# Attention's first loads and last sums, and the router's first rows, in a new order

## What was changed

In attention's beginning the centre rows of the first two units are loaded first, those of the third ahead of the first gather; the bias product (bv times Wo) moves from before all scores to between the first unit's second and third score quads, on another PSUM bank and out of another scratch tile; VectorE makes `wide` and `bvw` between its first two units' fractions, and the gather waits for `wide`. In its end the last half-sequence's key sums go to `ps_g`, its broadcasts to the four banks of `ps_s`, and its projections to `ps_x` and `ps_v`; the small DMAs of the sums and reciprocals are issued by SyncE instead of GpSimd. In the router the moments are taken in three groups: sequence 0, sequence 1 and the other six; sequence 1 is loaded once sequence 0 has landed, and the large router weight has a semaphore of its own.

```diff
-        bvw = feat[:].rearrange("p f n m -> p (f n m)")[:, 0:PAIRS * P].rearrange("p (j n) -> p j n", j=PAIRS)
+        bvw = prob[2][:].rearrange("p h s -> p (h s)")[:, 0:PAIRS * P].rearrange("p (j n) -> p j n", j=PAIRS)
...
-            sp.dma_start(wo_sb[:], wo.rearrange("(j p) d -> p j d", p=P)).then_inc(pro_in, 16)
-            sp.dma_start(bias_row[:], bo.partition_broadcast(P)).then_inc(pro_in, 16)
-            sp.dma_start(bv_sb[:], bv).then_inc(pro_in, 16)
-            sp.dma_start(tg[:], gate.partition_broadcast(P)).then_inc(pro_in, 16)
-            for n in range(16):
-                sp.dma_start(wcol[8 * n:8 * n + 8, :], wg_feat).then_inc(pro_in, 16)
...
+            load_centres(first)
+            sp.dma_start(tg[:], gate.partition_broadcast(P)).then_inc(tg_in, 16)
+            load_centres(first.plus(1))
+            load_keys(first)
+            sp.wait_ge(pro_dve, 1)
+            load_queries(first)
+            for n in range(16):
+                sp.dma_start(wcol[8 * n:8 * n + 8, :], wg_feat).then_inc(pro_in, 16)
             sp.wait_ge(pro_dve, 2)
-            load_queries(first)
-            load_keys(first)
-            load_centres(first)
-            load_centres(first.plus(1))
-            load_keys(first.plus(1))
-            sp.wait_ge(pro_dve, 6)
             load_z(first)
             load_y(first)
+            sp.dma_start(wo_sb[:], wo.rearrange("(j p) d -> p j d", p=P)).then_inc(pro_in, 16)
+            sp.dma_start(bv_sb[:], bv).then_inc(pro_in, 16)
+            sp.dma_start(bias_row[:], bo.partition_broadcast(P)).then_inc(pro_in, 16)
+            load_keys(first.plus(1))
+            load_centres(first.plus(2))
+            sp.wait_ge(pro_dve, 4)
             relabel(first)
-            load_centres(first.plus(2))
             load_centres(first.plus(3))
...
+            sp.wait_ge(added, (final.r + 1) * 2)
+            for i in range(4):
+                sp.dma_start(sums[32 * i:32 * i + 32, :], acc_s[32 * i:32 * i + 1, :, :]).then_inc(last_in, 16)
+            sp.wait_ge(rec_done, (final.r + 1) * 3)
+            for e in range(2):
+                for part, src in enumerate((rec_hi, rec_lo)):
+                    row = slice(2 * e + part, 2 * e + part + 1)
+                    for a in range(2):
+                        at = 32 * (2 * a + e)
+                        sp.dma_start(recs[row, a].bitcast(F32), src[at:at + 32, :].bitcast(F32)).then_inc(last_in, 16)
             store_rows(final.r - 1)
             load_rows(final.r)
             store_rows(final.r)
...
-            pool.wait_ge(pro_dve, 6)
...
-            gather_sums(final.r)
-            spread_reciprocals(final.r)
             add_bias(final.r)
...
-            act.wait_ge(pro_in, 320)
-            nc.scalar.activation(tg[:], tg[:], ACT.Tanh).then_inc(pro_act, 1)
-            act.wait_ge(pro_dve, 6)
+            act.wait_ge(tg_in, 16)
+            nc.scalar.activation(tg[:], tg[:], ACT.Tanh)
+            act.wait_ge(pro_dve, 1)
...
+                if u.n == 2 and q == 0:
+                    act.wait_ge(pro_pe, 1)
...
-            dve.wait_ge(pro_in, 320)
             dve.wait_ge(pro_pool, 8)
-            nc.vector.tensor_tensor(wide[:], mask.unsqueeze(1).to_broadcast([P, H, 16]), wcol.unsqueeze(2).to_broadcast([P, H, 16]),
-                                    ALU.mult).then_inc(pro_dve, 1)
-            nc.vector.tensor_copy(bvw, bv_sb[:].unsqueeze(2).to_broadcast([P, PAIRS, P])).then_inc(pro_dve, 1)
-            nc.vector.tensor_tensor(pick[:], ident[:, 0, :], ident[:, 1, :], ALU.add)
             nc.vector.tensor_copy(spread[:], sprd)
-            dve.wait_ge(pro_act, 1)
-            dve.wait_ge(pro_pe, 1)
-            nc.vector.tensor_tensor(bias_row[:], ps_g[:, 0, 0:D], bias_row[:], ALU.add).then_inc(pro_dve, 1)
-            dve.wait_ge(pro_dve, 5)
-            nc.vector.tensor_scalar(bias_row[:], bias_row[:], tg[:], None, ALU.mult).then_inc(pro_dve, 1)
+            nc.vector.tensor_tensor(pick[:], ident[:, 0, :], ident[:, 1, :], ALU.add).then_inc(pro_dve, 1)
+            def weights():
+                dve.wait_ge(pro_in, 304)
+                nc.vector.tensor_tensor(wide[:], mask.unsqueeze(1).to_broadcast([P, H, 16]), wcol.unsqueeze(2).to_broadcast([P, H, 16]),
+                                        ALU.mult).then_inc(pro_dve, 1)
+                nc.vector.tensor_copy(bvw, bv_sb[:].unsqueeze(2).to_broadcast([P, PAIRS, P])).then_inc(pro_dve, 1)
+            def bias():
+                dve.wait_ge(logs, 1)
+                dve.wait_ge(pro_pe, 1)
+                nc.vector.tensor_tensor(bias_row[:], ps_x[:, 0:D], bias_row[:], ALU.add).then_inc(pro_dve, 1)
+                dve.wait_ge(pro_dve, 6)
+                nc.vector.tensor_scalar(bias_row[:], bias_row[:], tg[:], None, ALU.mult).then_inc(pro_dve, 1)
...
             clip(first.plus(1))
+            weights()
             for part in range(3):
                 fractions(first.plus(1), part)
             clip(first.plus(2))
+            bias()
...
-                add_rows(final.r - 1, t)
-            for i in range(2):
-                keep_sums(final.r, i)
-            reciprocals(final.r)
+                add_rows(final.r - 1, t, (ps_x, ps_v)[t])
             for i in range(4):
-                normalize(final.r, 1, i)
+                dve.wait_ge(bc_done, final.r * 4 + (i + 1))
+                at = acc[1][:, 2 * i:2 * i + 2, :]
+                nc.vector.tensor_tensor(at, ps_s[i // 2][:, i % 2, :].rearrange("p (j s) -> p j s", j=2), at, ALU.mult).then_inc(normed, 1)
             for t in range(QB):
-                add_rows(final.r, t)
+                add_rows(final.r, t, (ps_x, ps_v)[t])
...
-            pe.wait_ge(pro_in, 320)
-            pe.wait_ge(pro_dve, 4)
-            for j in range(PAIRS):
-                last = nc.tensor.matmul(ps_g[:, 0, 0:D], bvw[:, j, :], wo_sb[:, j, :], start=j == 0, stop=j == PAIRS - 1)
-            last.then_inc(pro_pe, 1)
-            pe.wait_ge(pro_dve, 6)
+            pe.wait_ge(pro_dve, 3)
+            def bias():
+                pe.wait_ge(pro_in, 304)
+                pe.wait_ge(pro_dve, 5)
+                for j in range(PAIRS):
+                    last = nc.tensor.matmul(ps_x[:, 0:D], bvw[:, j, :], wo_sb[:, j, :], start=j == 0, stop=j == PAIRS - 1)
+                last.then_inc(pro_pe, 1)
...
             for q in range(QUADS):
+                if q == 2:
+                    bias()
                 scores(first, q)
...
+            def last_sums(i):
+                pe.wait_ge(tallied, (final.r + 1) * TALLIED - (2 - 2 * i))
+                for q in (2 * i, 2 * i + 1):
+                    for h in range(4):
+                        last = nc.tensor.matmul(ps_g[32 * h:32 * h + 32, i, (q % 2) * RQ:(q % 2 + 1) * RQ], ones[:], prob[2][:, 4 * q + h, :],
+                                                start=True, stop=True)
+                    last.then_inc(sum_done, 1)
+            def last_rows(r, half, t, js):
+                for j in js:
+                    last = nc.tensor.matmul(ps_x[:, 0:D] if t == 0 else ps_v[:, 0, :], acc[half][:, j, t * P:(t + 1) * P], wo_sb[:, j, :],
+                                            start=j == 0, stop=j == PAIRS - 1)
+                if js[-1] == PAIRS - 1:
+                    last.then_inc(out_done, 1)
             for q in range(QUADS):
                 values(final, q)
+            last_sums(0)
             pe.wait_ge(normed, final.r * 4)
+            last_rows(final.r - 1, 0, 0, range(PAIRS))
+            last_sums(1)
+            pe.wait_ge(acc_done, 4 * QUADS * 2 * B)
+            last_rows(final.r - 1, 0, 1, range(PAIRS))
+            pe.wait_ge(last_in, 64 + 128)
+            pe.wait_ge(exp_done, (final.n + 1) * QUADS)
             for i in range(4):
-                if i == 2:
-                    pe.wait_ge(x1_part, (final.r - 1) * QB + 1)
-                project(final.r - 1, 0, i)
+                nc.tensor.matmul(ps_s[i // 2][:, i % 2, :], spread[:], recs[:, :, RQ * i:RQ * i + RQ], start=True, stop=True).then_inc(bc_done, 1)
             pe.wait_ge(x1_part, final.r * QB)
-            for i in range(2):
-                add_up(final.r, 1, i)
-            pe.wait_ge(added, final.r * 2 + 2)
-            pe.wait_ge(acc_done, 4 * QUADS * 2 * B)
             for i in range(4):
-                if i > 0:
-                    pe.wait_ge(normed, final.r * 4 + i)
-                broadcast(final.r, i)
-            pe.wait_ge(normed, final.r * 4 + 4)
-            for i in range(4):
-                if i == 2:
-                    pe.wait_ge(x1_part, final.r * QB + 1)
-                project(final.r, 1, i)
+                pe.wait_ge(normed, final.r * 4 + i + 1)
+                for t in range(QB):
+                    last_rows(final.r, 1, t, (2 * i, 2 * i + 1))
...
-        EARLY = 2
         def group(b):
-            return 0 if b < EARLY else 1
+            return min(b, 2)
         def members(g):
-            return range(EARLY) if g == 0 else range(EARLY, B)
```

(101 more changed lines are left out.)

## What the kernel has to compute

```python
# x: 8 sequences x 512 rows x 256; 16 heads of 64; boxes: 4 coordinates for each row
def attention(q_in, keys, values, boxes):
    emb = box_relational_embedding(boxes)      # sin and cos of 100 * log(clip(|c_n - c_m| / size_n, 1e-3)) and of log size ratios
    g = relu(einsum("bnmd,hd->bhnm", emb, Wg) + bg)
    a = einsum("bhqd,bhkd->bhqk", q, k) / 8     # q, k, v = inputs @ W.T + b
    mn = softmax(log(clip(g, 1e-6)) + a)
    return einsum("bhqk,bhkd->bqhd", mn, v) @ Wo.T + bo

x = x + tanh(g_xattn) * attention(layernorm(x), ctx, ctx, boxes)
n = layernorm(x)
logits = silu(n @ rw1 + rb1) @ rw2 + rb2        # 8 experts, the best two of each row
x = x + tanh(g_ffn) * sum_over_best_two(prob_e * (silu(n @ w1[e] + b1[e]) @ w2[e] + b2[e]))
```

## Where the time went without the edit

| | before |
|---|---|
| time, median of 3 runs | 2442.88 us (2439.69 to 2445.44) |
| profiled execution, its own time | 2445.45 us |
| its span | 2443.8 us |
| TensorE matmul busy | 2164.3 us (89%) |
| VectorE busy | 1926.6 us (79%) |
| ScalarE busy | 1305.7 us (53%) |
| GpSimd busy | 979.0 us (40%) |

### Profiler output for the unedited kernel

The page is one execution under the profiler, slowest core; times in us unless marked ns, Lnnn a source line. Parts: engine busy times, 40 slices in busy tenths (PEclk is TensorE's granted clock), DMA queues, the critical chain, the costliest instruction groups (busy, mean ns, idle before and its releaser), DMA issues. The chain is left out here.

```text
span 2443.8 us, 45745 instructions
## 1 busy us (share of the span) xinstructions
PE 2164.3 (89%) x16782; PEld 1614.0 (66%) x16782; DVE 1926.6 (79%) x2720; ACT 1305.7 (53%) x1503; POOL 979.0 (40%) x959
## 2 busy tenths in 40 slices
PE   2599999975999999999999999998399299999997
PEld 1355555544666666666666666665276299999997
DVE  6478777764988888888898888887265399999996
ACT  3233333326766766666676666663155266666663
POOL 2122222213233433333343333331236377777776
PEclk8799999988999999999999999998699599999999
DMA  5333334345666666656666656652311677777773
GB/s 143 97 145 123 147 121 163 121 137 135 173 162 156 153 166 161 157 150 162 168 151 166 158 149 160 154 147 63 105 35 70 194 201 220 223 222 221 210 220 91
DMA packets 372081, 372.90 MB, mean 153 GB/s; under 512 B 75771, under 2 KB 335611, under 8 KB 371899
## 3 DMA queue, kind: packets, MB, share of 16 engines
q1 hardware_dynamic: 345080, 350.49, 50.4%
q0 software_dynamic: 22624, 20.26, 4.7%
q10 hardware_dynamic: 4224, 0.07, 0.1%
HBM read 221.23 MB, written 83.40 MB: 125 GB/s over the span
## 5 line engine op out<-in xcount | busy, mean ns | idle before, releaser
L920 ACT ACTIVATE att_prob<-att_ps_s 128x1024 f32<-128x1024 f32 x256 | 255.9, 1023 | 335.4 <-DVE att_prob L1030 264.1
L1009 DVE SCALAR_TENSOR_TENSOR att_prob<-att_ps_g,att_prob 128x512 f32<-128x512 f32 x512 | 328.4, 682 | 86.9 <-PE att_ps_g L1143 84.2
L470 DVE TENSOR_REDUCE prj_top<-prj_ps_s 128x2 f32<-128x1024 f32 x256 | 301.0, 1217 | 97.2 <-PE prj_ps_s L582 97.2
L853 POOL TENSOR_TENSOR att_dist<-att_cm,centre 128x256 f32<-128x256 f32 x128 | 89.1, 715 | 607.5 <-DVE att_turn L996 373.2
L1157 PE MATMUL att_ps_v<-att_prob,att_v 128*64 128x256 f32 x2048 | 282.8, 398 | 3.7 <-DVE att_acc L1018 3.7
L1143 PEld LDWEIGHTS att_ps_g<-att_wide,att_raw 64*128 64x128 f32 x4096 | 271.3, 189 | 14.2
L1143 PE MATMUL att_ps_g<-att_wide,att_raw 64*128 64x128 f32 x4096 | 272.4, 273 | 0.0
L1123 PE MATMUL att_ps_s<-att_q,att_k 64*128 64x256 f32 x2048 | 264.6, 378 | 0.0
L1030 DVE TENSOR_TENSOR att_prob<-att_prob 128x1024 f32<-128x1024 f32 x192 | 244.0, 1271 | 0.0
L1807 ACT ACTIVATE ex_hid<-ex_ps_h,ex_b 128x256 f32<-128x256 f32 x312 | 148.1, 475 | 172.9 <-PE ex_ps_h L1875 158.7
L1768 POOL TENSOR_TENSOR ex_w_lo<-ex_w,ex_w_hi 128x2048 fp32r<-128x2048 f32 x39 | 201.2, 5158 | 30.8 <-ACT ex_w_hi L1813 30.8
(11 more groups left out here) (270 smaller groups left out, 4970.0 us busy)
## 6 DMA issues: line engine op xcount, KB each, us to landing
ex_w<-in_w SPq DMA_DIRECT2D x78, 1024.0 KB, 5.4
att_raw<-att_feat SPq DMA_DIRECT2D x512, 128.0 KB, 3.3
att_k<-k_rows SPq DMA_DIRECT2D x64, 512.0 KB, 6.7
att_v<-v_rows SPq DMA_DIRECT2D x64, 512.0 KB, 5.9
q_rows<-prj_q_full SPq DMA_DIRECT2D x32, 512.0 KB, 2.7
k_rows<-prj_k_full SPq DMA_DIRECT2D x32, 512.0 KB, 3.5
v_rows<-prj_v_full SPq DMA_DIRECT2D x32, 512.0 KB, 4.4
att_q<-q_rows SPq DMA_DIRECT2D x16, 1024.0 KB
```

Source lines behind the costliest of these rows:

```text
L470: nc.vector.tensor_reduce(top[s.i][:, t, 2 * s.j:2 * s.j + 2], ps_s[t % 2][:], op=ALU.max, axis=AX).then_inc(max_done, 1)
L920: nc.scalar.activation(out, ps_s[q % 2][:].rearrange("p e (a s) -> p e a s", a=2), ACT.Exp).then_inc(exp_done, 1)
L1009: nc.vector.scalar_tensor_tensor(out=p, in0=ps_g[:, e, :].rearrange("p (h n) -> p h n", h=H), scalar=GEO_MIN, in1=p, op0=ALU.max, op1=ALU. ...
```

## Measured

New time over old: 0.9881, so faster.

| | before | changed |
|---|---|---|
| time, median | 2443.18 us (2439.69 to 2445.44, 4 runs) | 2412.44 us (2409.70 to 2418.56, 4 runs) |
| span of the profiled execution | 2443.8 us | 2409.2 us |

The ratio is 0.9881, with a 95% interval of 0.9866 to 0.9897: the changed kernel is faster by 1.0 to 1.3%.

A forecast was written before the change was run, and what follows sets the result against it. The prediction took attention's first unit to be bound by a chain of waits, not a busy engine. Gains of 12 (beginning), 10 (end) and 3 us (router) sum to 25 us, giving 2418 us, range 2408 to 2430.

The forecast's parts named there:

- Attention's beginning: Attention's first unit: distances start near 538 us and VectorE's first weighting near 568 us, a gain of 12 us.
- The start of the features' gather: Attention's first unit: the gather waits for the weight columns and output matrix, to about 555 us, against 565.39 us before.
- takes the bias product (bv times Wo) off this chain: Attention's first unit: the bias product no longer stands in the chain of waits to the first weighting; no separate size.
- carried through every later unit: Attention's units: the 12 us from the beginning persist to the end, as VectorE works without a gap from there.
- The forecast way to a slower kernel: Attention's beginning: crowded loads delay the first gather, idle TensorE keeps a low clock; about 2452 us, chance of slower 0.02.
- Attention's end: Attention's last half-sequence: reordered sums and separate banks together take 10 us off.
- the reordered sums: Attention's end: sums' first half moves ahead, second waits for only one half of the previous rows' product; about 5 us.
- separate PSUM banks: Attention's end: separate banks let broadcasts, normalizations and projection overlap; about 5 us more.
- The router: Router's beginning: first moments some 4 us earlier, partly given back by VectorE work ahead of the first product; 3 us net.

The follow-up runs named there:

- the eighth trace: The changed kernel with the last half-sequence's small DMAs of sums and reciprocals issued by GpSimd again instead of SyncE: 2410.88 us, ratio 0.9880 to the kernel before.

## Review

### Why the prediction was right, and where its steps missed

The kernel became faster by 30.7 us (2443.18 to 2412.44 us, ratio 0.9881, interval 0.9866 to 0.9897), where 25 us were forecast, and the time lies in the range of 2408 to 2430 us. The main cause is that waits were taken out at three passages where no engine is busy throughout: attention's beginning fell from 47.7 to 34.7 us, its end from 52.9 to 42.7 us, the router's beginning from 20.0 to 14.9 us. Each part alone made the kernel faster: the beginning alone had a ratio of 0.9947 (0.9926 to 0.9968), the end alone 0.9941 (0.9924 to 0.9958), the router alone 0.9975 (0.9959 to 0.9990). These ratios are worth about 13, 14 and 6 us, which agrees with the whole within their intervals. Three steps of the forecast were sized wrongly or rested on a wrong reason, and their errors in part cancelled, so that the sum came nearer than its terms deserved.

- **Attention's beginning, forecast 12 us, measured 12.9 us.** The squared centre distances were forecast near 538 us and VectorE's first weighting near 568 us; they came at 540.05 and 570.04 us, in a profile in which attention began 1.56 us later. The reading that the third unit's centre rows, queued behind the first gather, held back the first weighting was right: with that one load put back behind the gather, GpSimd sat idle for 24.2 us waiting for it and the beginning took 41.4 us. About half of the gain is this load (6.7 us).
- **The start of the features' gather was forecast at about 555 us and came at 559.68 us**, or 558.1 us less the later begin. VectorE's weight tile `wide`, on which it waits, waits in turn on one semaphore for its own weights, Wo and the bias row, and the bias row, issued at 553.34 us behind the 1 MB of Wo, came 5.9 us later. The forecast of the first weighting held all the same, as 13 us had been allowed from the gather to it and 10.4 us were needed. That one error made good the other was luck.
- **That the change takes the bias product (bv times Wo) off this chain was wrong.** It still stands ahead of the first weighting. TensorE idled 7.3 us for the product's input, ran it from 560.40 us for 5.09 us, and only then made the third and fourth score quads; ScalarE's last two exponentials ended at 568.95 us and the geometry product began at 568.52 us, as the gathered features came. The gather came last, by 0.65 us of TensorE's waiting, and the branch with the product ended only 1.1 us ahead of the first weighting at 570.04 us. In the run that moved only the end's small DMAs to GpSimd the product took 6.54 us, the first 5.8 us of them at a granted clock of 0.50 (the 1.2 GHz level). TensorE then didn't wait for the gather at all, and the first weighting came 36.5 us instead of 34.7 us after attention's begin. With the product ahead of all scores it came at 38.0 us.
- **The gain was forecast to be carried through every later unit, and it was.** With the new beginning alone the kernel took 2429.08 us, 13 us less than before. The 64 units take 1100 to 1108 us in eight traces, with no relation to the beginning in use: 1100.4 and 1102.9 us with the old one, 1107.2 and 1108.3 us with the new one. The profile pair shows 1108.0 and 1102.0 us, and those 6 us look like a gain of the change but lie within this spread. The reason given, that VectorE works without a gap, was not the right one: TensorE was busy 1068.71 of the 1102.00 us, VectorE 950.46 us.
- **The forecast way to a slower kernel didn't occur.** It had the first gather start later than before and TensorE keep a low clock into the units. The gather started at 559.68 us against 565.39 us before, and the granted clock of the units was 1.00 in both profiles.
- **Attention's end, forecast 5 us for the reordered sums and 5 us for separate PSUM banks, measured 10.1 us.** The sum was right and its terms were not: 7.0 us, 4.3 us and a loss of 1.1 us that the forecast left out. From the last weighting to the copy of the last sums it fell from 25.6 to 18.6 us, as those sums wait for one half of the previous rows' projection (4.01 us) and no longer for both (5.51 and 3.72 us before). From the copy to the first broadcast it grew from 10.3 to 11.4 us. From the broadcast to the store it fell from 16.95 to 12.7 us, as four broadcasts into four banks ran in one stretch of 2.07 us, with normalization and projection overlapping them. The forecast left out the change of queue, and the 1.1 us go with it, in a comparison across the old and the new end: with GpSimd as the issuer and the old end the stretch from copy to broadcast took 10.30, 10.31 and 10.33 us in three traces, with SyncE 11.41 or 11.42 us in four. With the new end and the small DMAs on GpSimd it took 11.3 us all the same, as the last reciprocals landed later, beside a 256 KB load that SyncE then issued earlier; no run separates that load. The Trainium skill says in "DMA: Bandwidth & Descriptors", section "Issuing engine by pattern", that the sync and scalar path is generally faster than the GpSimd one. For this chain of 12 small transfers these runs show the reverse, with 0.62 us from issue to issue on SyncE and 0.49 us on GpSimd.
- **The router, forecast 3 us, measured 5.1 us: this term was too small.** The first moments were forecast some 4 us earlier; from the first load to them it took 4.16 us instead of 8.76 us, 4.6 us less. The forecast then took some of it back for the second sequence's moments on VectorE ahead of the first product (1.40 + 0.38 us). But as many moments went from before the first normalization, so from the first moments to the first product it took 10.75 us against 11.25 us: nothing was given back. With the router alone changed, first load to first product took the same 14.8 us.

The rest of the difference between 28 us in the three stretches and the 30.7 us of the medians is within the spread of the runs, which reach from 2410 to 2419 us for the changed kernel. What makes the units differ by up to 8 us from one trace to the next was not settled. It points to the execution rather than the kernel that, with the small DMAs on GpSimd, the profiled execution (1108.3 us in the units) took 2419.54 us and the other three, of which there is no trace, 2408.71 to 2411.13 us.

### What to carry to other kernels

Where stages follow one another, read the passage between them as a chain of its own: list for the first heavy instruction every wait, those of instructions ahead of it in its engine's program too, and follow each to its place in the load queue. Here an unrelated clip two units ahead, fed by a load in the wrong place, held back the first weighting by 6.7 us. When a piece of work is moved to another place in an in-order engine, check that nothing behind it there is on the chain; and ask whether a small operand that opens the chain needs its own semaphore, so that it doesn't wait for a megabyte it doesn't use. That was not tried here, and by the trace it would gain little as things stand: `wide` alone earlier would free the gather, but the branch with the bias product ended only 1.1 us ahead of the first weighting.

When two profiles are compared, cut both at the same events and look at the stretches that the change doesn't touch: their difference (here 6 us of 35 in the units) is a measure of how far one pair of traces can be trusted, and runs of each part alone tell spread from effect.

### What the runs showed of the hardware

- A chain of 4 + 8 small SBUF-to-SBUF transfers (4 KB each) took 10.30 to 10.33 us from copy to broadcast in three traces with GpSimd as the issuer, and 11.41 or 11.42 us in four with SyncE. One issue followed the other after 0.49 us on GpSimd and 0.62 us on SyncE, and a transfer landed 1.6 us after its issue against 1.8 us.
- In the eighth trace GpSimd issued them beside a 256 KB load of SyncE's. The slowest of the last ones then landed 2.9 us after its issue, and the chain took 11.32 us.
- The same 16-matmul bias product took 5.09 us in one execution and 6.54 us in another at nearly the same place. TensorE had been idle 7.3 and 8.7 us before it, and the granted clock was 0.50 when it began; the clock rose to 1.00 2.8 us into the first and 5.8 us into the second, so that the means were 0.72 and 0.56. Such a product at the head of a chain carries that difference on to everything behind it.
